# One operand of three VectorE comparisons moved from SBUF to a PSUM bank, and five pieces made two instructions, in a four-layer graph network

**Profile.** One profiled execution on the slowest core, in us unless ns is written; L12 is line 12 of the kernel. 1 busy time (PEld: TensorE's weight loads), 2 busy tenths in 40 slices (PEclk: granted clock), 3 DMA queues, 4 the chain that ended last, 5 costly groups with the idle time before them and its releaser, 6 DMA issues.

```text
span 2948.6 us, 35890 instructions
## 1 busy us (share of the span) xinstructions
PE 2288.6 (78%) x13018; PEld 1478.0 (50%) x13018; DVE 1625.5 (55%) x3170; ACT 501.0 (17%) x805; POOL 1756.4 (60%) x1781
## 2 busy tenths in 40 slices
PE   3677767777777686777787788777879899999991
PEld 3455545555545454545555555555545344455551
DVE  3565666666666666666676666666646312221126
ACT  1011111111111111111111121111212211111113
POOL 7777777777777777777777777777741100012220
PEclk6555666666677777777677777777879899999995
DMA  6233333434343434444444445454559778687751
GB/s 215 74 95 97 96 105 102 121 95 123 105 129 105 135 114 123 131 140 123 134 137 135 138 144 153 141 156 146 160 130 261 283 275 300 236 292 253 253 194 44
DMA packets 453792, 456.51 MB, mean 155 GB/s; under 512 B 160549, under 2 KB 399626, under 8 KB 453354
## 3 DMA queue, kind: packets, MB, share of 16 engines
q1 hardware_dynamic: 233694, 281.21, 28.2%
q0 software_dynamic: 53584, 109.44, 13.0%
q10 hardware_dynamic: 166332, 63.48, 8.7%
HBM read 368.88 MB, written 85.11 MB: 154 GB/s over the span
## 4 chain that ended last, share of the span: by engine, by line
PE 49%; POOL 20%; DMA 15%; issue 9%; DVE 6%; DVEq 1%; ACT 0%; POOLq 0%; SPq 0%; ACTq 0%
POOL big L714 19%; PE pb L1392 13%; DMA big<-xw,big 12%; PE pb L1495 9%; PE pb L1496 9%; PE pb L1313 7%; DVE big L905 4%; PE pb L1365 3%; PE pb L1355 2%; PE pb L1424 2%; PE pb L1371 1%; DMA big<-at 1%; PE pb L1513 1%; DVEq L840 1%; DMA xw<-big 1%
## 5 line engine op out<-in xcount | busy, mean ns | idle before, releaser
L714 POOL DMA_INDIRECT big<-xw,big x1612 | 1616.6, 1003 | 495.1 <-issue 463.8
L1313 PE MATMUL pb<-big 64*128 64x512 f32 x808 | 331.1, 908 | 522.1 <-DVE big L905 520.3
L1392 PEld LDWEIGHTS pb<-big 128*128 128x128 f32 x3232 | 575.1, 276 | 235.0 <-issue 186.5
L905 DVE TENSOR_TENSOR big<-pb,big 128x512 f32<-128x512 f32 x404 | 260.1, 686 | 737.9 <-DMA big<-xw,big 732.5
L1599 ACT CAST tmp<-pb 128x784 f16<-128x784 f32 x392 | 318.3, 812 | 1736.0 <-PE pb L1365 1693.1
L1392 PE MATMUL pb<-big 128*128 128x64 f32 x3232 | 609.2, 367 | 0.4 <-DVE big L905 0.4
L830 DVE TENSOR_TENSOR big<-cols,big 128x1152 f16<-128x1152 f16 (+1 forms) x392 | 461.4, 1217 | 0.8
L833 DVE TENSOR_TENSOR big<-cols,big 128x196 f16<-128x196 f16 (+2 forms) x588 | 386.0, 709 | 0.0
L1313 PEld LDWEIGHTS pb<-big 64*128 64x128 f32 x808 | 82.0, 248 | 553.6 <-DVE big L905 548.1
L1365 PE MATMUL pb<-big 128*128 128x98 f16 x3136 | 263.5, 241 | 33.2 <-DVE big L833 31.6
L1365 PEld LDWEIGHTS pb<-big 128*128 128x128 f16 x3136 | 243.7, 124 | 75.2 <-DVE big L833 42.4
(11 more groups left out here) (225 smaller groups left out, 1655.1 us busy)
## 6 DMA issues: line engine op xcount, KB each, us to landing
at<-tmp SPq DMA_DIRECT2D x196, 392.0 KB
big<-at SPq DMA_DIRECT2D x24, 3200.0 KB, 11.3
big<-at SPq DMA_DIRECT2D x24, 3072.0 KB, 19.6
big<-at ACTq DMA_DIRECT2D x32, 896.0 KB
big<-xw,big POOLq DMA_INDIRECT x1612
big<-in_ea SPq DMA_DIRECT2D x202, 64.0 KB
big<-at SPq DMA_DIRECT2D x13, 896.0 KB
big<-at ACTq DMA_DIRECT2D x24, 336.0 KB
```

What stands on the lines that cost most here:

```text
L714: nc.gpsimd.indirect_dma_start(gath[:, T8 * (n % NG) + t % T8, :], None, xw_d, bass.IndirectOffsetOnAxis(ap=src_i[:, t:t + 1], axis=0)).th ...
L905: nc.vector.tensor_tensor(msg[:, T8 * (n % 2) + 4 * q:T8 * (n % 2) + 4 * q + 4, :], PB[:, q, :].rearrange("p (t f) -> p t f", f=D), gath[: ...
L1313: last = nc.tensor.matmul(PB[:, q, :], ea[4 * ED * q:4 * ED * q + 4 * ED, n % NG, :], edge_w[4 * ED * q:4 * ED * q + 4 * ED, 4 * q:4 * q + ...
L1392: last = nc.tensor.matmul(PB[:, 2 + n % 2, 0:WIN], msg[:, T8 * (n % 2) + t, :], hot_win[:, T8 * (n % 2) + t, :], start=(t == 0), stop=(t = ...
```

**Starting point.**

- median of 3 runs: 2952.72 us (2948.9 to 2958.49)
- the profiled execution: 2950.45 us, of which its span is 2948.6 us
- TensorE: 2288.6 us busy, 78% of the span, mean granted clock 0.771
- VectorE: 1625.5 us, 55%
- GpSimd: 1756.4 us, 60%
- ScalarE: 501.0 us, 17%

**Task.**

```python
x = layernorm(x + segment_sum((x @ W)[src] * (edge_attr @ edge_w), dst) + b)          # layer 0
x = layernorm(x + segment_sum(x[src], dst) / max(deg, 1) @ W_l.T + b_l + x @ W_r.T)   # layer 1
x = layernorm(x + segment_sum(x[src] * norm2[:, None], dst) @ weight + bias)          # layer 2
x = layernorm(x + gated_residual_batchnorm(segment_sum((x @ gcn_w)[src] * norm3[:, None], dst), x))
```

**Change tried.** The row of column numbers, `cols` (128 numbers and then 98), is no longer a float16 tensor in SBUF but a view of PSUM bank 7, in float32. `window_hot` reads its 64 column numbers from there too, where it read `cols_pf` in SBUF. The second input of all comparisons (`lokeyT` in float16, `rel` in float32) and all results stay in SBUF. The five instructions of `hots` become two, one for each of the two one-hot matrices. The two copies that fill `cols` before the loop (L789, L790) now write PSUM. Nothing else is changed.

```diff
-        cols = sb("cols", [P, P + KW], F16)
...
         PB = ctx.enter_context(nc.psum_tensor("pb", [P, 8, 512], F32))
+        cols = PB[:, 7, 0:P + KW]
...
             def window_hot(n):
                 at_tile = T8 * (n % 2)
-                nc.vector.tensor_tensor(hot_win[:, at_tile:at_tile + T8, :], cols_pf[:, 0:WIN].unsqueeze(1).broadcast_to([P, T8, WIN]),
+                nc.vector.tensor_tensor(hot_win[:, at_tile:at_tile + T8, :], cols[:, 0:WIN].unsqueeze(1).broadcast_to([P, T8, WIN]),
                                         rel[:, n * T8:n * T8 + T8].unsqueeze(2).broadcast_to([P, T8, WIN]), ALU.is_equal).then_inc(s_hotw, 1)
...
                 at_pair = NPR * (j % HS)
-                for g0, g1 in ((0, 9), (9, NPR)):
-                    nc.vector.tensor_tensor(hot_lo[:, at_pair + g0:at_pair + g1, :], cols[:, 0:P].unsqueeze(1).broadcast_to([P, g1 - g0, P]),
-                                            lokeyT[:, b % 3, c + g0:c + g1].unsqueeze(2).broadcast_to([P, g1 - g0, P]), ALU.is_equal)
-                for g0, g1 in ((0, 2), (2, 13), (13, NPR)):
-                    last = nc.vector.tensor_tensor(hot_key[:, at_pair + g0:at_pair + g1, :], cols[:, P:P + KW].unsqueeze(1).broadcast_to([P, g1 - g0, KW]),
-                                                   lokeyT[:, b % 3, P + c + g0:P + c + g1].unsqueeze(2).broadcast_to([P, g1 - g0, KW]), ALU.is_equal)
+                nc.vector.tensor_tensor(hot_lo[:, at_pair:at_pair + NPR, :], cols[:, 0:P].unsqueeze(1).broadcast_to([P, NPR, P]),
+                                        lokeyT[:, b % 3, c:c + NPR].unsqueeze(2).broadcast_to([P, NPR, P]), ALU.is_equal)
+                last = nc.vector.tensor_tensor(hot_key[:, at_pair:at_pair + NPR, :], cols[:, P:P + KW].unsqueeze(1).broadcast_to([P, NPR, KW]),
+                                               lokeyT[:, b % 3, P + c:P + c + NPR].unsqueeze(2).broadcast_to([P, NPR, KW]), ALU.is_equal)
                 last.then_inc(s_hot, 1)
```

**Effect.** Faster: a run takes 3.2% less time than it did.

The changed kernel takes 2858.74 us in the median (2854.39 to 2863.06, 8 runs) against 2953.54 us before (2948.64 to 2958.49, 8 runs): ratio 0.9679, interval 0.9668 to 0.9689. The profiled execution took 2860.27 us, its span 2858.4 us. The forecast was 2860 us.

What follows compares the result with a forecast made beforehand. The prediction took POOL's back-to-back gathers to bound the edge loop. From the profiled 2950.45 us it took 93.5 us of gather stretching and added 3 us of remaining holds: 2860 us, 3.1% faster, range (8 in 10) 2846 to 2893.

Steps and rivals of the forecast that it cites:

- POOL's own instructions are the length of the loop: Edge loop: 1612 gathers and 25 `slots_in` with their gaps, 2143 us in all, account for the loop's 2141 us.
- The surplus is the hold of two-SBUF comparisons: Gathers beside L830 and L796: stretched from 945 ns median to 1003 mean by comparisons reading two SBUF inputs; 93.5 us.
- its point of 0.12 us: In each gather, 0.12 us after its start: it stands until a running two-SBUF comparison ends, then needs 0.82 us more.
- Size: 93.5 - 3 us: Gathers in the edge loop: the whole surplus goes, less holds that stay; gain 90.5 us, bounds 0 and 101.6.
- residual holds: Gathers still held by L898, L813, L812 and the one-off passes L932 and L926: 6.2 us at most, 3 taken.
- formula of an even spread: A hold of h beginning anywhere in POOL's period of 1.25 us costs h x h / (2 x 1.25).
- No cost of the PSUM operand on VectorE: Comparisons on DVE: no change per number with float32 column numbers in PSUM; upper bound +4.3 us a step.
- Merging worth nothing now, harmful in SBUF: Five `hots` instructions made two: DVE gains 0.2 to 0.3 us a step, worth nothing; harmful if instructions still stop POOL.
- the rival with the long hold: Merged `hots` comparisons still hold gathers wherever the operand lies: 2.2 us a step against 0.48, +335 us, 3285 us; 4%.
- VectorE and TensorE have room: Edge loop: in a step of 10.15 us DVE needs 6.9 and PE 8.0; 0 net taken for it.
- No waits of POOL for PE or DVE over 10 us in all: Sign in the profile after: the prediction is wrong if POOL shows over 10 us of such waits in all.
- Longest gather under 2 us: Sign in the profile after: gathers 943 to 950 ns in the mean, with the maximum under 2 us and seldom met.

**Why the prediction was right.**

By its own steps:

- **POOL's own instructions are the length of the loop.** Right: the gathers are busy for 90.6 us less, and the last one starts 93.3 us earlier; the runs with seven and six gathers follow the same line for another 490 us.
- **The surplus is the hold of two-SBUF comparisons.** Right, and shown from both sides: the same comparison costs 0 or 62 us by the place of one input, and putting the column numbers back in SBUF with the instructions merged costs 363 us over the changed kernel. The stretched gathers end 0.81 to 0.82 us behind the comparison in that run too. The Trainium skill says that two SBUF inputs contend with a GpSimd instruction that reads SBUF, and that one does not outside VectorE's 2-port modes (SBUF — State Buffer, "Who interferes with whom"). The rows of L924 and L927 agree with it. The prediction left out the condition on the modes, and the row of the copy L770, one SBUF input and an indirect DMA of 3.92 us, shows that it cannot be left out; that L770 runs in such a mode is not shown here. The probe that the same section tells of, in which tensor_tensor did not stall DMAs issued by GpSimd, does not carry over to an indirect DMA, here 1175 ns against 947 in the mean. What a gather needs at its point of 0.12 us, the read of its column of `src_i` or something else, no run here tells.
- **Size: 93.5 - 3 us.** The mean fell to 947 ns, 2 above the median: 3.2 us of residual holds, where I took 3. This is luck in part. The formula of an even spread gave 6.2 us, and I halved it by judgement. The two passes cost 2.8 us where it gave 2.6, L898 (now L896) 1.0 where it gave 1.8, and L812 and L813 nothing where it gave 1.8. For the comparisons of the other runs it was too high: 10.6 us where it gave 29 to 37 for `window_hot`, 62 where it gave 71 to 86 for one more comparison. It is luck as well that 2860 us was met to 1 us: two terms that stood at nothing, the idle time ahead of the gathers (-2.5 us) and the stretch behind the last one (+3.1 us), cancelled.
- **No cost of the PSUM operand on VectorE.** Right: L829 takes 2282 ns (2.28 us forecast), L831 1778 ns (1.78), and L796 679 ns against 690.
- **Merging worth nothing now, harmful in SBUF.** Right: nothing that the runs can tell from noise, and +363 us. The price of the rival with the long hold, 2.2 us a step for the two comparisons of `hots`, was 1.8.
- **VectorE and TensorE have room.** Right. DVE waits 657.7/195 = 3.4 us a step for gathers. PE waits 2.2 us a step for L903, more than the 2.0 forecast, since its own busy time fell from 8.0 to 7.7 us a step; its granted clock in the loop was 0.74 against 0.71.
- **No waits of POOL for PE or DVE over 10 us in all.** Missed as it was put: 18.6 + 15.2 + 1.2 = 35 us stand against PE and DVE in the profile after. But these are 115 cases of 0.30 us, the bare gap, and the kernel before had 31 us of the same. The sign was badly chosen, since it could not tell a right prediction from a wrong one. What it was meant to catch is seen in the idle time ahead of the gathers, 492.6 us against 495.1.
- **Longest gather under 2 us.** Missed: 2.36 us, under L924 at 124.8 us. I had listed this pass among the residual holds, but did not work out that it can catch a gather for most of its length.

**What to carry to other kernels.**

When an engine shows a steady share below one all through a stage, look at the minimum, the median and the mean of its instruction and at the gap ahead of it: here the median and the gap gave the floor, and the mean less the median gave the gain. Compare stretched and unstretched neighbours in the timeline by the number and the memory of the inputs first, and by the operation only then (the copy L770 holds with one input). Under contention that blocks, count which instructions the held ones are caught under before relieving any, since the hold of one can be handed on to the next: `window_hot` alone in PSUM gained nothing, the two comparisons of `hots` without it gained 84 of 95 us. Make instructions longer only once they no longer hold anything.

**What the runs showed of the hardware.**

- An indirect DMA of 128 rows occupies GpSimd for 0.944 to 0.947 us in the median with a gap of 0.30 us. A comparison on VectorE with both inputs in SBUF, if it runs 0.12 us after the DMA's start, delays the DMA's end to 0.81 or 0.82 us behind its own. The comparison itself loses little: 505 ns against 454 for 294 numbers.
- A VectorE instruction of 1.82 us with one SBUF input and its result in SBUF (L927) left the gather at 0.94 us. A float32 copy of 3.45 us, also from SBUF to SBUF with one input (L770), held an indirect DMA to 0.82 us behind its end.
- A comparison costs VectorE the same with float16 or float32 column numbers and from SBUF or PSUM: 1353, 1352 and 1351 ns for 1152 numbers.
- TensorE's share of a stage is no measure of how near it is to being the bound: with the step shortened from 10.1 to 7.7 us, the granted clock rose from 0.74 to 0.86 of full speed, and the same matmuls took 15% less time.
